# Output projection of attention in high and low fp32r parts, with turned y in other banks, another order around it and another tail

### What is the reference?

```python
y = jnp.einsum('bhnm,bhme->bhne', A, v)
z = 1.0 / (jnp.einsum('bhlf,bhlf->bhl', qf, jnp.cumsum(kf, axis=2)) + EPS)
y = y * z[..., None]
out = y.transpose(0, 2, 1, 3).reshape(b, l, N_HEADS * V_DIM) @ Wo
...
x = _layernorm(x + _L0_attn_ref(x, L0_attn_Wq, L0_attn_Wk, L0_attn_Wv, L0_attn_Wo), axis=-1)
...
C1 = _route_combine_weights(xa, U1, K_ROUTE, TAU)
C2 = _route_combine_weights(xa, U2, K_ROUTE, TAU)
C3 = _route_combine_weights(xa, U3, K_ROUTE, TAU)
h = jax.nn.gelu(_mixture(xf, C1, W1), approximate=False)
y = _mixture(h, C2, W2) + C3 @ b2
...
x = _layernorm(x + _L0_ffn_ref(x, ...), axis=-1)
```

### What does the change do?

Turned y and Wo are each split into a high part, rounded to fp32r, and a low part, the rest. `project_y` then accumulates 24 matmuls of fp32r operands in place of eight 32-bit ones. ScalarE's copy of turned y writes the high part, and VectorE subtracts it from the PSUM bank (`y_low`); VectorE splits Wo once, in step 0. The first half of turned y goes to bank FB instead of A. `grow_state` of half 0 comes ahead of `query_rest` and of the third unit of the first expert layer, and ScalarE squares both halves of the scores ahead of the gelu. In the tail, the router weights of the last chunk are transposed and their bias is multiplied ahead of the hidden layer, one unit of the second layer goes from VectorE to ScalarE, the last chunk's products go to `prod1`, and VectorE makes the last output.

```diff
-        wo_sb = sb("wo_sb", [P, NH * DV // P, D])
+        wo_hi, wo_lo = (sb(f"wo_{n}", [P, NH * DV // P, D], F32R) for n in ("hi", "lo"))
...
+        wo_raw = x1_all[:, NCH // 2:NCH]
...
-        yT = sb("yT", [P, NH * DV // P, P])
+        yT_hi, yT_lo = (sb(f"yT_{n}", [P, NH * DV // P, P], F32R) for n in ("hi", "lo"))
...
-        TURN_Y_BANKS = [(A, EB)] * (NCH - 1) + [(A, bank[0])]
+        TURN_Y_BANKS = [(FB, EB)] * (NCH - 1) + [(A, bank[0])]
...
-                sp.dma_start(wo_sb[:], wo.rearrange("(t p) d -> p t d", p=P)).then_inc(in_wo, 16)
+                sp.dma_start(wo_raw, wo.rearrange("(t p) d -> p t d", p=P)).then_inc(in_wo, 16)
...
                 def turn_y(k, u):
 
-                    pe.wait_ge(yn_ready, 2 * k + u + 1)
+                    pe.wait_ge(yn_ready, 2 * k + (2 if k < LAST else u + 1))
...
                 def project_y(k):
 
                     if k == 0:
-                        pe.wait_ge(in_wo, 16)
-                    for j in range(NH * DV // P):
+                        pe.wait_ge(wo_ready, 2)
+                    tiles = NH * DV // P
+                    for j in range(tiles):
                         if j % 4 == 0:
                             pe.wait_ge(yt_ready, 2 * k + j // 4 + 1)
-                        mm = nc.tensor.matmul(EB[:, 0:D], yT[:, j, :], wo_sb[:, j, :],
-                                              start=(j == 0), stop=(j == NH * DV // P - 1))
+                        if j == 0 and k < LAST:
+                            pe.wait_ge(yt_lo_ready, 2 * k + 2)
+                        nc.tensor.matmul(EB[:, 0:D], yT_hi[:, j, :], wo_hi[:, j, :], start=(j == 0), stop=False)
+                        nc.tensor.matmul(EB[:, 0:D], yT_hi[:, j, :], wo_lo[:, j, :], start=False, stop=False)
+                    for j in range(tiles):
+                        if k == LAST and j % 4 == 0:
+                            pe.wait_ge(yt_lo_ready, 2 * k + j // 4 + 1)
+                        mm = nc.tensor.matmul(EB[:, 0:D], yT_lo[:, j, :], wo_hi[:, j, :], start=False, stop=(j == tiles - 1))
                     mm.then_inc(wo_done, 1)
...
+                def turn_last_mix():
+
+                    pe.wait_ge(mix_ready, LAST + 1)
+                    pe.wait_ge(b2_ready, LAST)
+                    nc.tensor.transpose(FB[0:NE, 3 * P:4 * P], mix_all[:, LAST, 2, :], ident).then_inc(last_mix_turned, 1)
+
+                def turn_last_hidden():
+
+                    pe.wait_ge(h_ready, LAST + 1)
+                    pe.wait_ge(b2_ready, LAST + 1)
+                    nc.tensor.transpose(FB[:, 2 * P:3 * P], hh[:], ident).then_inc(turned, 1)
+
                 def bias2(c):
 
                     if c == 0:
                         pe.wait_ge(in_b2, 16)
-                    pe.wait_ge(took, c + 1)
-                    pe.wait_ge(h_lo_ready, c + 1)
+                    if c < LAST:
+                        pe.wait_ge(took, c + 1)
+                        pe.wait_ge(h_lo_ready, c + 1)
+                    else:
+                        pe.wait_ge(last_mix_took, 1)
...
                     turn_y(k, 1)
-                    if k == 0:
-                        pe.wait_ge(in_routers, 16 * 3)
-                        nc.tensor.matmul(FB[:, 0:NR * NE], pw_sb[:], uT_sb[:], start=True, stop=True).then_inc(rw_done, 1)
-                    pe.wait_ge(yt_ready, 2 * k + 1)
+                    grow_state(k, 0, range(3 if k else 0, HPB))
                     if k:
                         pe.wait_ge(prod1_a, c + 1)
                         pe.wait_ge(prod1_v, 2 * c + 1)
                     query_rest(n)
+                    pe.wait_ge(yt_lo_ready, 2 * k + 1)
                     if k:
                         first(c, 1)
-                    grow_state(k, 0, range(3 if k else 0, HPB))
+                    else:
+                        pe.wait_ge(in_routers, 16 * 3)
+                        nc.tensor.matmul(FB[:, 0:NR * NE], pw_sb[:], uT_sb[:], start=True, stop=True).then_inc(rw_done, 1)
                     scores(n)
                     project_y(k)
...
                 turn_x1(g)
                 bias2(f)
+                route(g)
                 pe.wait_ge(prod1_a, f + 1)
                 second(f, 2)
-                route(g)
                 second(f, 1)
-                second(f, 0)
                 first(g, 2)
                 pe.wait_ge(yt_ready, 2 * g + 2)
                 first(g, 0)
                 first(g, 1)
-                pe.wait_ge(z_ready, g + 1)
-                for _ in range(3):
-                    keep_steady(A, 512)
-                pe.wait_ge(b2_ready, f + 1)
-                turn(g)
-                keep_steady(A, 512)
+                second(f, 0)
+                turn_last_mix()
+                keep_steady(A, 512, xT_all)
                 bias2(g)
-                pe.wait_ge(prod2_a, f + 1)
+                keep_steady(A, 512, xT_all)
+                turn_last_hidden()
+                keep_steady(A, 512, xT_all)
+                pe.wait_ge(prod2_a, f + 2)
                 second(g, 2)
...
-                    nc.scalar.activation(yT[:, 4 * u:4 * u + 4, :], TURN_Y_BANKS[k][u][:].rearrange("p (j n) -> p j n", j=4),
+                    nc.scalar.activation(yT_hi[:, 4 * u:4 * u + 4, :], TURN_Y_BANKS[k][u][:].rearrange("p (j n) -> p j n", j=4),
...
                     score_squares(n, 0)
+                    score_squares(n, 1)
                     if k:
                         gelu(c)
-                    score_squares(n, 1)
...
                 take_hidden(f)
+                take_turned_x1(g)
                 load_table(ACT.Exp)
-                take_turned_x1(g)
                 routing_exp(g)
                 second_products(f)
+                first_products(g)
+                second_products(f, 0)
+                take_last_mix()
                 load_table(ACT.Gelu)
-                first_products(g)
                 gelu(g)
                 take_hidden(g)
                 output(f - 1)
                 second_products(g)
                 output(f)
-                output(g)
...
+                def y_low(k, u):
+
+                    dve.wait_ge(yt_ready, 2 * k + u + 1)
+                    nc.vector.tensor_tensor(yT_lo[:, 4 * u:4 * u + 4, :], TURN_Y_BANKS[k][u][:].rearrange("p (j n) -> p j n", j=4),
+                                            yT_hi[:, 4 * u:4 * u + 4, :], ALU.subtract).then_inc(yt_lo_ready, 1)
...
-                    nc.vector.tensor_tensor(prod2[:, NE // 2, :, 0], FB[:, 0:D], x1_all[:, c], ALU.add).then_inc(b2_ready, 1)
+                    prod = prod2 if c < LAST else prod1
+                    nc.vector.tensor_tensor(prod[:, NE // 2, :, 0], FB[:, 0:D], x1_all[:, c], ALU.add).then_inc(b2_ready, 1)
...
+                def last_output():
+
+                    dve.wait_ge(ors_ready, LAST + 1)
+                    nc.vector.tensor_scalar(x1_all[:, LAST], x1_all[:, LAST], omv[:, 0:1], ors[:], ALU.subtract, ALU.mult).then_inc(last_o_ready, 1)
...
                         key_diagonal(0)
+                        dve.wait_ge(in_wo, 16)
+                        nc.vector.tensor_copy(wo_hi[:], wo_raw).then_inc(wo_ready, 1)
+                        dve.wait_ge(wo_ready, 1)
+                        nc.vector.tensor_tensor(wo_lo[:], wo_raw, wo_hi[:], ALU.subtract).then_inc(wo_ready, 1)
...
+                    if k:
+                        first_mult(c, 0)
+                    y_low(k, 0)
+                    if c >= 1:
+                        output_stats(c - 1)
+                    y_low(k, 1)
+                    if k == 0:
                         dve.wait_ge(rw_done, 1)
                         nc.vector.tensor_copy(route_w[:], FB[:, 0:NR * NE]).then_inc(rw_ready, 1)
-                    if k:
-                        first_mult(c, 0)
-                    if c >= 1:
-                        output_stats(c - 1)
                     if k:
                         first_mult(c, 1)
...
                 normalize(g, 1)
+                y_low(g, 0)
                 first_mult(f, 0)
+                y_low(g, 1)
                 first_mult(f, 1)
                 first_sum(f)
                 add_residual(g)
@@ -1092,20 +1149,20 @@
                 choose(g)
                 second_mult(f, 1)
                 routing_sum(g)
-                second_mult(f, 0)
+                output_stats(f - 1)
                 first_mult(g, 0)
                 first_mult(g, 1)
                 first_sum(g)
-                output_stats(f - 1)
+                add_bias2(g)
                 second_sum(f, 0)
                 hidden_low(g)
                 second_sum(f, 1)
-                add_bias2(g)
+                output_stats(f)
                 second_mult(g, 1)
-                output_stats(f)
                 second_mult(g, 0)
                 second_sum(g)
                 output_stats(g)
+                last_output()
...
-                    step(nc.gpsimd.tensor_tensor(ors[:], ove[:], power_col, ALU.pow))
```

(73 more changed lines are left out.)

### Where does the old version spend its time?

One profiled execution on the slowest core, in us unless ns is written; L12 is line 12 of the kernel. 1 busy time (PEld: TensorE's weight loads), 2 busy tenths in 40 slices (PEclk: granted clock), 3 DMA queues, 4 the chain that ended last, 5 costly groups with the idle time before them and its releaser, 6 DMA issues.

```text
span 381.1 us, 13559 instructions
## 1 busy us (share of the span) xinstructions
PE 359.5 (94%) x5653; PEld 280.7 (74%) x5653; DVE 266.4 (70%) x664; ACT 265.6 (70%) x533; POOL 176.8 (46%) x272
## 2 busy tenths in 40 slices
PE   7999999999999999999999999999999999999882
PEld 3566778778777877778787777878778878878651
DVE  3535487767768776786777677787767869775884
ACT  3685767877876776787777677767767876766552
POOL 2299533463725436272554627256462725411122
PEclk9999999999999999999999999999999999999997
DMA  7910000000000000000000000000000000000000
GB/s 244 272 53 2 3 2 4 9 2 3 9 2 9 3 9 2 3 9 3 9 3 3 10 2 9 2 10 3 3 8 3 9 2 9 3 9 2 2 0 22
DMA packets 5412, 7.30 MB, mean 19 GB/s; under 512 B 668, under 2 KB 4200, under 8 KB 5352
## 3 DMA queue, kind: packets, MB, share of 16 engines
q1 hardware_dynamic: 5208, 6.35, 5.4%
q10 hardware_dynamic: 144, 0.09, 0.1%
HBM read 5.39 MB, written 1.05 MB: 17 GB/s over the span
## 4 chain that ended last, share of the span: by engine, by line
PE 44%; POOL 21%; issue 18%; ACT 8%; DVE 8%; POOLq 0%; DVEq 0%; ACTq 0%
POOL kf L1157 13%; PE ef L438 7%; PE s L399 6%; ACT prod L704 4%; PE abcd L319 3%; PE ef L376 2%; PE abcd L305 2%; PE abcd L328 2%; PE ef L373 2%; PE ef L328 2%; ACT yT L672 2%; PE abcd L330 2%; PE abcd L329 2%; POOL x_lo L1128 1%; DVE x_all L999 1%
## 5 line engine op out<-in xcount | busy, mean ns | idle before, releaser
L1157 POOL TENSOR_TENSOR kf<-k 128x1088 f32<-128x1088 f32 x30 | 66.7, 2243 | 10.0 <-ACT k L746 10.0
L373 PE MATMUL ef<-st,qf 128*64 128x66 f32 x960 | 59.1, 224 | 2.3
L376 PE MATMUL ef<-v,at 128*64 128x66 f32 x1024 | 60.3, 222 | 0.2 <-issue 0.2
L373 PEld LDWEIGHTS ef<-st,qf 128*64 128x64 f32 x960 | 51.8, 137 | 5.5 <-issue 2.8
L376 PEld LDWEIGHTS ef<-v,at 128*64 128x64 f32 x1024 | 53.8, 137 | 1.3 <-issue 1.3
L642 ACT ACTIVATE qf<-abcd,cst 128x1024 f32<-128x1024 f32 x32 | 33.9, 1111 | 21.4 <-PE abcd L291 19.0
L877 DVE SCALAR_TENSOR_TENSOR at<-abcd,cst 128x1024 f32<-128x1024 f32 x32 | 39.1, 1224 | 9.3 <-ACT abcd L655 7.7
L693 ACT ACT_TABLE_LOAD x32 | 41.1, 1283 | 1.7 <-PEq L1286 1.2
L953 DVE TENSOR_TENSOR prod<-ef,mix_all 128x512 f32<-128x512 f32 x28 | 19.4, 692 | 31.2 <-PE ef L330 31.2
L655 ACT ACTIVATE abcd<-abcd,cst 128x1024 f32<-128x1024 f32 x32 | 34.5, 1082 | 6.5 <-PE abcd L319 4.7
L399 PEld LDWEIGHTS s<-v,kf 128*64 128x64 f32 x840 | 28.1, 137 | 12.6 <-issue 10.8
(11 more groups left out here) (195 smaller groups left out, 891.1 us busy)
## 6 DMA issues: line engine op xcount, KB each, us to landing
out<-x_all SPq DMA_DIRECT2D x16, 64.0 KB, 1.5
xT_all<-xT SPq DMA_DIRECT2D x1, 960.0 KB, 8.1
w_raw<-w1T SPq DMA_DIRECT2D x1, 768.0 KB, 4.4
w_raw<-w2T SPq DMA_DIRECT2D x1, 768.0 KB, 10.7
w_raw<-wkv SPq DMA_DIRECT2D x1, 640.0 KB, 5.8
wo_sb<-wo SPq DMA_DIRECT2D x1, 512.0 KB, 9.1
wqk_sb<-wqk SPq DMA_DIRECT2D x1, 256.0 KB, 3.0
cst<-consts SPq DMA_DIRECT2D x1, 128.0 KB, 3.9
```

Source lines behind the costliest of these rows:

```text
L373: nc.tensor.matmul(ef[half, p, c:c + VW], qf[k % 2][:, h, half], st[:, h, :], start=first, stop=False, skip_group_check=True)
L376: mm = nc.tensor.matmul(ef[half, p, c:c + VW], at[:, h, half], v1[:, h, :], start=first and not k, stop=True, skip_group_check=True)
L1157: nc.gpsimd.tensor_tensor(out4, here, ahead, ALU.mult).then_inc(kp_ready, 1)
```

### How fast was the old version?

| | |
|---|---|
| time, median of 3 runs | 383.42 us (382.97 to 384.54) |
| the profiled execution: time / span | 382.92 us / 381.1 us |
| granted TensorE clock, mean | 0.994 of 2.4 GHz |
| TensorE matmul (PE) busy | 359.5 us, 94% |
| TensorE weight load (PEld) busy | 280.7 us, 74% |
| VectorE (DVE) / ScalarE (ACT) busy | 266.4 us, 70% / 265.6 us, 70% |
| GpSimd (POOL) busy | 176.8 us, 46% |

### What did the forecast say?

TensorE, busy for 94% of the span, was taken as the bound. 7.7 us in 14 chunks, less 2 us slack, plus 1 us first chunk, less 1 us tail, gave about +6 us: 389 us, range 374 to 397.

### Faster or slower?

New time over old: 1.0302, so slower.

| | before | changed |
|---|---|---|
| time, median of 4 runs | 383.51 us (382.97 to 384.54) | 395.31 us (394.80 to 395.45) |
| ratio to before | | 1.0302, 95% interval 1.0278 to 1.0325 |
| the profiled execution: time / span | 382.92 / 381.1 us | 395.45 / 393.7 us |

The change made the kernel 11.8 us slower. These are lines of parts 1 and 2 of the page of the changed kernel: busy time of each engine, and the granted TensorE clock in 40 slices of the span, in tenths.

A forecast was written before the change was run, and what follows sets the result against it.

The forecast's parts named there:

- the price of a pass: Projection: each of 24 fp32r passes takes 0.117 us, held by its weight load; 2.8 us, 0.83 us more in a chunk.
- the slack at other waits: Waits elsewhere in the kernel: some slack there may take back 2 us of the 7.7 us added in 14 chunks.
- the first chunk: First chunk: splitting the weights early on VectorE delays it by about 1 us.
- the tail: End of kernel: the reordered tail, with last output on VectorE and an earlier bias, gives back about 1 us.
- The rest of the query features would stop waiting: Each chunk: the rest of the query features no longer waits for the copy of turned y, saving 0.28 us.
- 14 chunks at 0.55 us, 7.7 us: Loop: 0.55 us more a chunk, dearer projection less the query features' wait, makes 7.7 us in 14 chunks.
- VectorE's two subtractions in a chunk: VectorE in each chunk: two subtractions of about 0.69 us, mostly inside its idle time.
- The strongest way to the other side: Projection: if loads hide, a pass costs about 0.065 us, the projection 1.56 us, kernel near 373 us; faster had 0.27.

### Why the direction and the price of a pass were right, and the size wrong

The main cause: the projection in parts needs 24 loads of turned y as the weight tile in each of 16 chunks, and passes that each load such a tile follow each other every 0.11 us, with 128 streamed columns and with 64 alike. So the projection grew from 1.98 to 2.83 us, on a chain of waits on which TensorE was already the limit. With the eight plain products put back, and everything else of the change kept, the kernel took 380.2 us in place of 395.3 us. Of these 15.1 us, 11.1 us come with the eight passes of the low part: with these left out, and all work on VectorE for the parts kept, the kernel took 384.2 us. The tail accounts for the other 4.0 us (34.03 us in that run, 29.81 us with the plain products). The banks, the order and the new tail by themselves made the kernel 3.4 us faster than before.

The forecast of slower was right. Its time, 389 us, was 6.3 us short: it forecast 5.6 us more than before, and 11.8 us were measured. Three terms of its sum failed: the slack at other waits, the first chunk and the tail.

- **A pass would cost 0.117 us because of its weight load, not its columns: right.** The traces show 0.11 us from pass to pass and 2.83 us for 24, where 2.8 us was forecast. With only 64 of the 128 columns streamed the first 16 passes still came every 0.11 us. With the eight passes of the low part left out, an early step fell from 23.05 to 22.15 us, that is 0.90 / 8 = 0.11 us for a pass. That it is the load is read from this; a narrower tile was not tried. The Trainium skill, page "TensorE: Matmul & The Clock Gate", section "LDWEIGHTS (loading the stationary operand)", gives the number of columns of the tile divided by 1.2 as the nanoseconds of a load, an estimate of 107 ns for 128 columns; the trace agrees, with 0.11 us from load to load. The section "Back-to-back issue gap" of that page of the Trainium skill states 81 ns from matmul to matmul for 128 columns in a stream of loads and matmuls; this kernel shows 0.11 us, and the trace decides.
- **The rest of the query features would stop waiting, 0.28 us in a chunk: right.** Ahead of them TensorE was idle for 3.9 us in the 14 steps from the first routing to the 15th, and for 0.0 us in the changed kernel. With the plain products put back, an early step took 22.20 us against 22.43 us before. A late step gained only 0.05 us (21.65 against 21.70 us), as TensorE waited there for VectorE's masked scores instead, 1.4 us in the 14 steps; behind the longer projection of the changed kernel this wait is 0.0 us.
- **14 chunks at 0.55 us, 7.7 us: right.** The 14 steps took 7.5 us more (318.87 against 311.34 us): TensorE was busy for 11.2 us more and idle for 3.7 us less. Late steps lost 0.51 us each, early ones 0.62 us.
- **Slack at other waits would take back 2 us: wrong.** Nothing came back; the 7.5 us are the whole of the 7.7 us. Without the wait of the query features, TensorE had been idle for 2.7 us in the 14 steps, and was idle for 3.0 us after the change.
- **VectorE's two subtractions in a chunk would fit into its idle time: right in the steps, wrong in the tail.** With the subtractions kept and the eight low passes left out, an early step took 22.15 us, no more than the 22.20 us without any subtraction. For the tail see below.
- **The first chunk would lose 1 us to the splitting of the weights: mis-sized.** The stretch from the first scores to the first routing grew by 2.33 us. With the plain products put back it still grew by 1.03 us, so the order and the banks cost that much there; the second scores began 15.21 us behind the first ones instead of 14.19 us. The other 1.30 us are the projection itself, 0.85 us, which the sum left out for this chunk, and about 0.45 us for the split: the second normalization of the changed kernel began on VectorE right behind it, 0.46 us later after the first scores than with the plain products put back and no split.
- **The new tail would give back 1 us: wrong in sign.** The stretch from the 15th routing to the end took 33.84 us, against 31.72 us before. The new order of the tail was worth more than forecast: with the plain products put back it took 29.81 us, 1.9 us less than before. But the parts added 4.0 us to it, and the sum put nothing for them there. VectorE's subtractions came ahead of the sum for the gelu of the chunk before, which began 3.4 us behind the start of the last normalization, instead of 1.9 us both before and with the plain products put back. TensorE then stood almost idle for 1.6 us, and its granted clock behind that was 0.53 for 7.2 us. With two matmuls that no one reads put into that gap, the clock stayed at 1.00, the tail took 31.29 us and the kernel 393.1 us in place of 395.3 us. So 2.2 us of the 11.8 us are the clock. The rest of what the parts added, 1.5 us by the profiled executions, is as much as the sum for the gelu came later. The passes are not what cost the time here: with the eight of the low part left out and the subtractions kept, the tail took 34.03 us.
- **The strongest way to the other side, loads that hide (0.065 us for a pass, 373 us): it did not come.** Passes every 0.11 us, with 128 and with 64 streamed columns, rule it out.

In short, by the profiled executions: 7.5 us in the steps, 2.3 us in the first chunk, 2.1 us in the tail and 0.6 us by which the first scores began later make 12.5 of the 12.6 us between the two spans. The 0.6 us are spread between executions: with half of the columns streamed, a kernel that begins as the changed one does, the first scores began at 11.27 us, earlier than the 11.37 us before. The steps were forecast; the slack, the first chunk and the tail made the error. It stays open which of the order and the banks cost the first chunk its 1.03 us, as they were not tried apart.

### What carries over to other kernels?

Splitting an operand into fp32r parts trades two passes of plain 32-bit data for three, so what it gains depends on how many columns each loaded tile meets. In this kernel 512 columns take 3 x 0.23 = 0.69 us in parts against 0.86 us plain, but 128 columns take 3 x 0.11 = 0.33 us against 2 x 0.124 = 0.25 us, since an fp32r pass took 0.11 us with 128 columns and with 64 alike. When a term is priced for the loop, price it also for the first round and the tail, where other work waits for it, and look at what waits behind it: an idle stretch of TensorE there can be paid twice, once as the wait (1.5 us here) and once as the clock (2.2 us here).

### What did the runs show of the hardware?

Streaming half of the columns past the same loads did not save time and made the kernel 13 us slower: in the chunk that was looked at, TensorE was busy without a gap, and the granted clock fell from 1.00 to 0.55 in the 4.4 us behind the first 16 passes. Six early steps had a mean granted clock of 0.87 to 0.93 and took 24.56 to 26.09 us; two had 1.00 and took 23.02 and 23.03 us. So a TensorE that the profile counts as busy can lose its clock too; all that it did before the fall was ordinary work of the chunk and these passes of 64 columns. In the tail of the changed kernel the clock fell to 0.53 behind 1.6 us with almost no work, and with the eight low passes left out it was 0.64 in a stretch of 7.5 us that began 2.5 us behind an idle time of 2.39 us. In the kernel before TensorE was idle for 0.89 us at that point, and the clock stayed at 1.00, as it did with the gap filled.
